# A macaron block on eight cores: five loads of up weights become three

## The chip, the cores and the metric

One Trainium2 chip, all 8 of its cores. Each core runs the same program on its own sequence of 512 tokens; nothing is exchanged between them. The time of an execution is the device time of the slowest core in microseconds (us).

## The reference

Per core, `x` is 512 x 128 in float32. Cut to what matters:

```python
x = x + 0.5 * ffn(layernorm(x))
x = x + attention(layernorm(x))        # 16 heads of 8, xpos rotation, causal softmax
x = x + 0.5 * ffn(layernorm(x))

def ffn(x):                            # D = 128, 16 experts of 64, top 2, and a shared expert of 128
    scores = softmax(x @ Wg.T)
    cw = top-2 scores, zero elsewhere
    h = act(einsum('td,edh->teh', x, W1))       # act(u, g) = u * silu(g)
    z = einsum('te,teh,ehd->td', cw, h, W2)
    return z + act(x @ Ws1) @ Ws2
```

## The kernel before

The 512 tokens are worked in two halves of 256. `n` counts the four feed-forward runs (first layer halves 0 and 1, second layer halves 2 and 3). The first projection of the feed-forward, here the up weights `w_up`, has nine chunks: chunk 0 is the shared expert, chunks 1 to 8 hold two experts each. A chunk has a `u` side and a gate side of 128 columns each, so it is 1024 bytes on each of the 128 partitions. The work goes by five units: unit 0 is chunk 0 (128 KB), units 1 to 4 are two chunks each (256 KB, 2048 bytes to a partition).

The products are made in three terms. `up_parts[0]` is the weight rounded to a short float (ScalarE, `up_high`, line 1034), `up_parts[1]` is what the rounding leaves (`up_low`: GpSimd at line 874 for units 1, 3 and 4, VectorE at line 1275 for units 0 and 2), and `xf_parts` holds the same two parts of the normalised features. `up` (line 353) issues three matmuls for a chunk and side, so a unit of two chunks takes 6 for the gate and 6 for the other side. The parts are made once and serve all four runs.

All loads are issued by SyncE, in the order written, into one queue; each has its own semaphore. The raw up weights land in `up_whole`, a view of the space that `probs_b` has later, so the profile names these loads `probs_b<-in_w_up`. The order on each engine is written out by hand. ScalarE, at the start:

```python
up_high(0)
feature_copy(0)
feature_high(0)
up_high(1)
up_high(2)
gate_exp(0)
up_high(3)
up_high(4)
gate(0, 0)
```

`feature_copy` (line 1040) and `feature_high` (line 1047) copy the transposed features of half 0; `gate_exp` is the exponential of the router's softmax; `gate` is the silu of a unit. GpSimd has `inverse_root(0)`, `up_low(1)`, `ones_values(0)`, `up_low(3)`, `up_low(4)`. TensorE fills its waits with matmuls on zeros (`keep_warm`, line 603), makes the features and the router's logits, then unit 0, two fillers, and with `gate_up(0, 1)` begins the units 1, 2, 3 and the gate side of unit 4: 42 matmuls of line 353 in a row. `gate_up` waits for the unit's low part. Behind them come the routing weights (line 334), their spreading over the hidden columns (line 344) and the down projections (line 384).

Of the kernel before, what the change touches and what calls it, by code (L numbers as in the profile page):

```python
# [37 lines left out]

UNITS = [[0]] + [[1 + 2 * i, 2 + 2 * i] for i in range(NPAIR // 2)]
NU = len(UNITS)  # L40
EARLY_DOWNS = 5
NF = 2 * NHALF
ACT_SLOTS, SPREAD_SLOTS, PRODUCT_SLOTS, HID_SLOTS = 3, 3, 5, 5
# [30 lines left out]
def build(nc, t, out):  # L74
    with ExitStack() as ctx:
# [3 lines left out]
        def sem(name):  # L79
            return ctx.enter_context(nc.semaphore(name))  # L80

        def sems(name, n):
            return [sem(f"{name}{i}") for i in range(n)]
# [3 lines left out]
        for pack, (dt, parts) in PACKS.items():  # L87
# [70 lines left out]
        up_whole = probs_b[:].rearrange("p u w h s -> p (u w h s)")[:, 0:NCH * 2 * P].rearrange("p (c h f) -> p c h f", c=NCH, h=2)  # L158
# [8 lines left out]
        s_x = sems("s_x", NHALF)  # L167
        s_first, s_sel, s_rows, s_late, s_out = (
            sem(n) for n in ("s_first", "s_sel", "s_rows", "s_late", "s_out"))
        s_up = sems("s_up", NU)  # L170
        s_downs = sems("s_downs", 2)
        s_stack = [sems(f"s_stack{h}_", NGRP) for h in range(NHALF)]
        s_warm, s_up_hi, s_zeroed, s_ones, s_table, s_rounded, s_ones_bf, s_ident, s_eye, s_cleared, s_padded, s_mask, s_mask_t, s_heads = (
# [2 lines left out]
        s_mzero = sems("s_mzero", NHALF)  # L176
        s_up_lo = sems("s_up_lo", NU)
        s_dve = sem("s_dve")
# [21 lines left out]
        def tiles(h):  # L200
            return slice(h * HT, (h + 1) * HT)
# [10 lines left out]
        def unit(n, u):  # L212
            return n * NU + u

        def pair_unit(n, u):
            return n * (NU - 1) + u - 1

# [6 lines left out]
        def hid_when(n, u):  # L224
            if u == 0:
                return s_prod, unit(n, u) + 1
            return (s_hid_dve, by_dve(n, u) + 1) if (n, u) in WEIGHTED_BY_DVE else (s_hid_pool, by_pool(n, u) + 1)
# [49 lines left out]
        def _(pe):  # L277
# [5 lines left out]
            def wait(signal, count):  # L283

                if waited.get(signal.name, 0) < count:
                    waited[signal.name] = count
                    pe.wait_ge(signal, count)

            def claim(bank, *use):

                if bank in in_bank:
                    before = in_bank[bank]
                    for signal, count in freed_by[before[0]](*before[1:]):
                        wait(signal, count)
                in_bank[bank] = use
                bank_of[use] = ps[:, bank]
                return bank_of[use]
# [69 lines left out]
            def ffn_down(n, u, bank=None, banks=None):  # L367
# [5 lines left out]
                elif u == 0:  # L373
                    claim(bank, "ffn_out", n)
                wait(s_downs[UNITS[u][-1] >= EARLY_DOWNS], 16)
                wait(*hid_when(n, u))
                final = k == NF * NU - 1
                places = [(i, j) for i in range(HT) for j in range(len(UNITS[u]))] if final else [
                    (i, j) for j in range(len(UNITS[u])) for i in range(HT)]
                for i, j in places:  # L380
# [4 lines left out]
                              hid[:, k % HID_SLOTS, j * HALF + i * P:j * HALF + (i + 1) * P], c["w_down"][:, UNITS[u][j], :],  # L385
                              start=first, stop=(u == NU - 1 and j == len(UNITS[u]) - 1), skip_group_check=True)
                    if final and (i, j) == (0, len(UNITS[u]) - 1):
# [432 lines left out]
        @block.sync  # L820
        def _(sp):
            sp.dma_start(x_all[:, tiles(0), :], x_dram[:, tiles(0), :]).then_inc(s_x[0], 16)
            sp.dma_start(up_whole[:, 0:1], t["w_up"][:, 0:1]).then_inc(s_up[0], 16)
            sp.dma_start(packs["first"][:], t["first"]).then_inc(s_first, 16)
            for u in range(1, NU):
                chunks = slice(UNITS[u][0], UNITS[u][-1] + 1)
                sp.dma_start(up_whole[:, chunks], t["w_up"][:, chunks]).then_inc(s_up[u], 16)
            sp.dma_start(x_all[:, tiles(1), :], x_dram[:, tiles(1), :]).then_inc(s_x[1], 16)
            sp.dma_start(packs["selectors"][:], t["selectors"]).then_inc(s_sel, 16)
            cut = EARLY_DOWNS * D  # L830
            sp.dma_start(packs["downs"][:, 0:cut], t["downs"][:, 0:cut]).then_inc(s_downs[0], 16)
            sp.dma_start(packs["downs"][:, cut:], t["downs"][:, cut:]).then_inc(s_downs[1], 16)
            sp.dma_start(packs["late"][:], t["late"]).then_inc(s_late, 16)

            sp.dma_start(packs["rows"][:], t["rows"].rearrange("(d h) w -> h d w", h=NH)).then_inc(s_rows, 16)

            def result(part, count):
                sp.wait_ge(s_res, count)
                sp.dma_start(out_dram[:, part, :], x_all[:, part, :]).then_inc(s_out, 16)

            result(tiles(0), NHALF + 1)
            result(slice(HT, HT + 1), NHALF + 2)
            result(slice(HT + 1, NT), NHALF + 3)
            sp.wait_ge(s_out, 16 * 3)
# [185 lines left out]
        def _(sc):  # L1030
            def up_high(u):
                chunks = slice(UNITS[u][0], UNITS[u][-1] + 1)
                sc.wait_ge(s_up[u], 16)
                nc.scalar.copy(up_parts[0][:, chunks], up_whole[:, chunks]).then_inc(s_up_hi, 1)

            def feature_copy(m):
# [76 lines left out]
            sc.wait_ge(s_table, 1)  # L1113
            nc.scalar.activation(table_out[:], table_in[:], ACT.Exp)
# [7 lines that stand above are left out]
# [500 lines left out]
```

## Time and profile before

| | us |
|---|---|
| median of 3 runs | 105.61 (105.07 to 105.84) |
| the profiled execution's own time | 105.02 |
| its span, first to last instruction, slowest core | 103.3 |
| spans of the 8 cores | 102.9 to 103.3 |
| busy in the span: TensorE, VectorE, ScalarE, GpSimd | 97.7, 76.8, 65.4, 46.1 |

The span leaves out 1.7 us that lie around the instructions. Busy shares are means over stages with different limits; what sets the end is read from the chain of work that ended last. Unless a row says otherwise, times are counted from the start of the span of core 1, the slowest. The granted TensorE clock is given as a share of 2.4 GHz.

### The profile page before, as it was taken

How to read it: one execution, taken by the hardware profiler on the slowest of the kernel's cores; microseconds unless marked ns; L12 is line 12 of the kernel's file. 1: busy time of each engine (PE TensorE's matmuls, PEld its weight loads, DVE VectorE, ACT ScalarE, POOL GpSimd, SP SyncE). 2: the span in 40 equal slices, each digit the busy share in tenths (PEclk: the TensorE clock that was granted, in tenths of full speed). 3: DMA queues.
4: the chain of work that ended last, by engine and by line, in shares of the span. 5: the costliest groups of instructions: out<-in, count | busy, mean ns of one | idle time of the engine just before them, and what ended most of it. 6: DMA issues, size and time to landing. Idle time of an engine off the chain costs nothing.

```text
span 103.3 us, 3122 instructions; the slowest of 8 cores (102.9 to 103.3 us)
## 1 busy us (share of the span) xinstructions
PE 97.7 (95%) x1226; PEld 79.3 (77%) x1226; DVE 76.8 (74%) x206; ACT 65.4 (63%) x125; POOL 46.1 (45%) x93
## 2 busy tenths in 40 slices
PE   5969999999999999999899999999999999999990
PEld 1347998999999867757766666665886999999990
DVE  5659899927667699999999898887805472876951
ACT  5147956993752162977676968969998922696100
POOL 7405954569796021162625634335186592400000
PEclk9999999999999999999999999999999999999999
DMA  2989998100000000000000000000000000000101
GB/s 53 146 198 294 327 276 200 48 0 0 0 10 0 0 0 6 3 0 6 0 6 0 0 6 0 6 0 3 6 0 0 0 6 0 0 0 0 51 6 51
DMA packets 2702, 4.42 MB, mean 43 GB/s; under 512 B 384, under 2 KB 1536, under 8 KB 2560
## 3 DMA queue, kind: packets, MB, share of 16 engines
q1 hardware_dynamic: 2688, 4.22, 16.0%
q8 instruction: 10, 0.16, 0.6%
q14 instruction: 4, 0.03, 0.1%
HBM read 3.96 MB, written 0.26 MB: 41 GB/s over the span
## 4 chain that ended last, share of the span: by engine, by line
PE 72%; DVE 16%; POOL 3%; issue 3%; DMA 3%; ACT 1%; DVEq 0%; POOLq 0%
PE ps L353 25%; PE ps L384 16%; PE ps L571 8%; DVE neg_max L1412 4%; PE ps L509 4%; PE ps L344 4%; DVE neg_max L1410 3%; DMA x_all<-in_x 3%; PE ps L460 2%; DVE neg_max L1409 2%; PE ps L395 2%; PE ps L581 2%; PE ps L323 1%; PE ps L435 1%; POOL rstd L909 1%
## 5 line engine op out<-in xcount | busy, mean ns | idle before, releaser
L353 PE MATMUL ps<-xf_parts,up_parts 128*128 128x256 f32 x216 | 30.2, 289 | 0.2 <-POOL up_parts L874 0.2
L353 PEld LDWEIGHTS ps<-xf_parts,up_parts 128*128 128x128 f32 x216 | 27.0, 189 | 0.9 <-POOL up_parts L874 0.7
L384 PE MATMUL ps<-c_downs,hid 128*128 128x128 f32 x144 | 18.0, 275 | 0.0
L1412 DVE TENSOR_REDUCE neg_max<-ps 128x2 f32<-128x768 f32 (+1 forms) x16 | 16.6, 1084 | 1.1 <-PE ps L470 1.0
L384 PEld LDWEIGHTS ps<-c_downs,hid 128*128 128x128 f32 x144 | 17.1, 192 | 0.1
L884 POOL TENSOR_TENSOR hid<-product,spread 128x512 f32<-128x512 f32 x10 | 12.7, 1279 | 8.6 <-ACT spread L1065 7.0
L1099 ACT ACTIVATE probs_b<-ps 128x1024 f32<-128x1024 f32 (+1 forms) x16 | 14.0, 921 | 2.3 <-PE ps L509 2.0
L1337 DVE TENSOR_TENSOR product<-ps,act 128x512 f32<-128x512 f32 x16 | 10.8, 686 | 3.0 <-PE ps L353 2.7
L1073 ACT ACTIVATE act<-ps 128x512 f32<-128x512 f32 (+1 forms) x20 | 10.6, 561 | 1.7 <-PE ps L353 1.7
L460 PE MATMUL ps<-stacked 32*128 32x256 f32 (+1 forms) x96 | 9.4, 317 | 0.6 <-DVE neg_max L1412 0.3
L509 PE MATMUL ps<-q_less,stacked 32*128 32x256 f32 (+1 forms) x96 | 9.5, 307 | 0.2
L460 PEld LDWEIGHTS ps<-stacked 32*128 32x128 f32 x96 | 5.9, 183 | 3.5 <-DVE neg_max L1412 1.0
L509 PEld LDWEIGHTS ps<-q_less,stacked 32*128 32x128 f32 x96 | 6.3, 183 | 2.0 <-issue 0.5
L1065 ACT COPY spread<-ps 128x512 f32<-128x512 f32 x10 | 5.9, 599 | 2.8 <-PE ps L344 2.8
L571 PE MATMUL ps<-probs_b,v_aug 128*32 128x256 f32 (+1 forms) x128 | 7.6, 358 | 0.0
L909 POOL TENSOR_TENSOR rstd<-var,minus_half 128x2 f32<-128x2 f32 x6 | 4.2, 706 | 7.4 <-DVE var L1258 7.2
L892 POOL TENSOR_SCALAR_AFFINE_SELECT probs_a<-probs_a 128x512 f32<-128x512 f32 x8 | 5.0, 636 | 4.5 <-ACT probs_a L1099 4.5
L903 POOL CAST m_parts<-neg_max 128x8 bf16<-128x8 f32 x8 | 1.8, 225 | 11.5 <-DVE neg_max L1412 6.0
L1099 ACT ACTIVATE probs_a<-ps 128x768 f32<-128x768 f32 x8 | 6.4, 810 | 0.7 <-PE ps L509 0.5
L892 POOL TENSOR_SCALAR_AFFINE_SELECT probs_b<-probs_b 128x512 f32<-128x512 f32 x8 | 4.9, 636 | 4.0 <-ACT probs_b L1099 3.9
L603 PE MATMUL ps<-probs_a 128*128 128x512 bf16 x15 | 5.3, 505 | 1.2 <-DVE probs_a L1429 1.2
L470 PE MATMUL ps<-eye_bf,mask_t 32*128 32x32 bf16 x256 | 6.2, 174 | 0.0
(116 smaller groups left out, 174.4 us busy)
## 6 DMA issues: line engine op xcount, KB each, us to landing
c_rows<-in_rows SPq DMA_DIRECT2D x1, 1026.0 KB, 13.3
probs_b<-in_w_up SPq DMA_DIRECT2D x4, 256.0 KB, 6.0
c_late<-in_late SPq DMA_DIRECT2D x1, 512.0 KB, 10.3
c_selectors<-in_selectors SPq DMA_DIRECT2D x1, 320.0 KB, 6.9
c_downs<-in_downs SPq DMA_DIRECT2D x1, 320.0 KB, 8.0
x_all<-in_x SPq DMA_DIRECT2D x2, 128.0 KB, 4.5
c_downs<-in_downs SPq DMA_DIRECT2D x1, 256.0 KB, 8.1
probs_b<-in_w_up SPq DMA_DIRECT2D x1, 128.0 KB, 3.6
```

What stands on the lines that cost most here:

```text
L353: last = mm(bank[:, i * HALF:(i + 1) * HALF], up_parts[a][:, ch, side, :], xf_parts[n][:, b, :], start=(e == 0), stop=(e == len(UP_TERMS) ...
L384: last = mm(out, hid[:, k % HID_SLOTS, j * HALF + i * P:j * HALF + (i + 1) * P], c["w_down"][:, UNITS[u][j], :], start=first, stop=(u == N ...
L460: mm(two[:, s, col:col + n], stacked[h][rows, g, at * P:(at + 1) * P], stacked[kh][rows, g, HALF:HALF + n], start=(step == 0), stop=False, ...
L470: last = mm(two[:, s, diag + b * ROWS:diag + (b + 1) * ROWS], mask_t[rows, b, :], eye_bf[rows, :], start=False, stop=True, skip_group_chec ...
L509: last = mm(two[:, s, col:col + HALF - q0], stacked[side][rows, g, HALF + j % 2 * P:HALF + (j % 2 + 1) * P], q_less[rows, g, q0:HALF], sta ...
L571: last = mm(bank[32 * hh:32 * hh + 32, q0:HALF], v_aug[kh][:, j % 2, g * GH + hh, :], probs(h, g, kh)[:, hh, col:col + HALF - q0], start=( ...
L884: nc.gpsimd.tensor_tensor(hid[:, k % HID_SLOTS, :], product[:, k % PRODUCT_SLOTS, :], spread[:, place % SPREAD_SLOTS, :], ALU.mult).then_i ...
L892: nc.gpsimd.affine_select(out=blocks, in_=blocks, compare_op=ALU.is_ge, fill=0.0, base=0, pattern=[[0, 4], [1, P]], channel_multiplier=-1) ...
L1073: nc.scalar.activation(act[:, k % ACT_SLOTS, 0:w], bank_of["gate", n, u][:, 0:w], ACT.Silu).then_inc(s_act, 1)
L1099: nc.scalar.activation(probs(h, g, side)[:, 2 * p:2 * p + 2, 0:w], bank_of["scores", h, g, side, p][:, :, 0:w], ACT.Exp).then_inc(s_p[p], 1)
L1337: v.tensor_tensor(out, bank_of["up", n, u][:, 0:w], act[:, k % ACT_SLOTS, 0:w], ALU.mult).then_inc(s_prod, 1)
L1412: v.tensor_reduce(out[:, i], two[:, :, 0:(3 + i) * P], AX.X, ALU.max, negate=True).then_inc(s_max[p], 1)
```

## The change

Units 1 and 2 are loaded by one transfer, units 3 and 4 by another. Each is 512 KB, with 4096 bytes in a row for each partition. `UP_MOVES` lists which units a transfer carries, and a unit's copy on ScalarE waits for the semaphore of the transfer that carries it. Unit 0 keeps its own. Sizes in all, the layout in memory and the order of the bytes stay.

```diff
+UP_MOVES = [[0], [1, 2], [3, 4]]
...
-        s_up = sems("s_up", NU)
+        s_up = sems("s_up", len(UP_MOVES))
...
-            for u in range(1, NU):
-                chunks = slice(UNITS[u][0], UNITS[u][-1] + 1)
-                sp.dma_start(up_whole[:, chunks], t["w_up"][:, chunks]).then_inc(s_up[u], 16)
+            for move, units in enumerate(UP_MOVES):
+                if move:
+                    chunks = slice(UNITS[units[0]][0], UNITS[units[-1]][-1] + 1)
+                    sp.dma_start(up_whole[:, chunks], t["w_up"][:, chunks]).then_inc(s_up[move], 16)
...
-                sc.wait_ge(s_up[u], 16)
+                sc.wait_ge(s_up[[u in units for units in UP_MOVES].index(True)], 16)
```

On SyncE, the queue's issues at the start of the program, before (shapes are partitions x elements of 4 bytes):

```order
L822 DMA x_all<-in_x 128x2x128
L823 DMA probs_b<-in_w_up 128x256
L824 DMA c_first<-in_first 128x48
L827 DMA probs_b<-in_w_up 128x512 x4
L828 DMA x_all<-in_x 128x2x128
L829 DMA c_selectors<-in_selectors 128x1280
```

and now:

```order
L823 DMA x_all<-in_x 128x2x128
L824 DMA probs_b<-in_w_up 128x256
L825 DMA c_first<-in_first 128x48
L829 DMA probs_b<-in_w_up 128x1024 x2
L830 DMA x_all<-in_x 128x2x128
L831 DMA c_selectors<-in_selectors 128x1280
```

Two transfers of twice the width stand where four stood, and the second half of `x` is two places nearer to the front.

On ScalarE, the first instructions with the semaphores that they wait for, before:

```order
L1034 CAST up_parts0<-probs_b 128x256 [waits s_up0]
L1040 COPY xf0<-ps 128x256 [waits s_xnt]
L1047 CAST xf_parts0<-ps 128x256 [waits s_xnt]
L1034 CAST up_parts0<-probs_b 128x512 [waits s_up1]
L1034 CAST up_parts0<-probs_b 128x512 [waits s_up2]
L1053 ACTIVATE lex,lsum<-lsh 128x16 [waits s_lsh]
L1053 ACTIVATE lex,lsum<-lsh 128x16
L1034 CAST up_parts0<-probs_b 128x512 [waits s_up3]
L1034 CAST up_parts0<-probs_b 128x512 [waits s_up4]
L1073 ACT_TABLE_LOAD
```

and now, where s_up1 is the semaphore of units 1 and 2, and s_up2 that of units 3 and 4:

```order
L1036 CAST up_parts0<-probs_b 128x256 [waits s_up0]
L1042 COPY xf0<-ps 128x256 [waits s_xnt]
L1049 CAST xf_parts0<-ps 128x256 [waits s_xnt]
L1036 CAST up_parts0<-probs_b 128x512 [waits s_up1] x2
L1055 ACTIVATE lex,lsum<-lsh 128x16 [waits s_lsh]
L1055 ACTIVATE lex,lsum<-lsh 128x16
L1036 CAST up_parts0<-probs_b 128x512 [waits s_up2] x2
L1075 ACT_TABLE_LOAD
```

The instructions stand as they stood; the copies of a pair now share one wait. The other engines' rows are the same but for their line numbers.

## Rows read from the trace of the kernel before

**Rows 1.** Spans of the cores 1 and 6, with the mean granted TensorE clock

```profile
core 1: 103.3 us, clock 1.000
...
core 6: 103.0 us, clock 1.000
```

**Rows 2.** Chain that ended last, core 1, shares of the span by engine

```profile
PE 72%; DVE 16%; POOL 3%; issue 3%; DMA 3%; ACT 1%; DVEq 0%; POOLq 0%
```

**Rows 3.** The same chain in order of time: start us, us, what

```profile
7.29 0.53 ACT up_parts L1034
...
7.88 1.28 POOL up_parts L874
...
9.21 5.30 PE ps L353 x42
```

**Rows 4.** Chain in order of time, core 6, around the load of unit 1

```profile
2.25 4.58 DMA probs_b<-in_w_up
...
6.85 0.63 ACT up_parts L1034
...
8.88 5.30 PE ps L353 x42
```

**Rows 5.** Timeline of core 1, SyncE's issues of units 1 to 4: start us, us

```profile
2.25 1.84 SPq L827 DMA_DIRECT2D probs_b<-in_w_up  x4
```

**Rows 6.** Issues of line 827, core 1: units 1 and 2 alone, then all four

```profile
DMA to landing us min/median/max: 4.7/5.3/5.8
...
DMA to landing us min/median/max: 4.7/6.0/6.4
```

**Rows 7.** Timeline of ScalarE, core 1: start us, us, engine, line, operation [idle before <-releaser]

```profile
7.17 0.63 ACT L1034 CAST up_parts<-probs_b 128x512 fp32r<-128x512 f32 x1
8.55 0.62 ACT L1034 CAST up_parts<-probs_b 128x512 fp32r<-128x512 f32 x1 [0.74 <-DMA probs_b<-in_w_up]
...
9.48 1.23 ACT L1034 CAST up_parts<-probs_b 128x512 fp32r<-128x512 f32 x2
...
10.73 1.28 ACT L1073 ACT_TABLE_LOAD   x1
```

**Rows 8.** Timeline of ScalarE, core 3, copies of units 1 and 2

```profile
6.82 0.63 ACT L1034 CAST up_parts<-probs_b 128x512 fp32r<-128x512 f32 x1
8.43 0.62 ACT L1034 CAST up_parts<-probs_b 128x512 fp32r<-128x512 f32 x1 [0.98 <-DMA probs_b<-in_w_up]
```

**Rows 9.** Core 1 by stretches: engines' busy us, then granted clock, DMA share, GB/s

```profile
7.00:8.50 1.50, 1.47 (x12) 1.34 (x12) 1.06 (x5) 0.80 (x3) 0.62 (x1) 1.00 0.85 255
...
11.50:14.00 2.50, 2.50 (x24) 2.50 (x23) 2.40 (x10) 1.88 (x4) 1.23 (x2) 1.00 0.97 318
14.00:17.00 3.00, 3.00 (x29) 2.85 (x28) 2.84 (x7) 2.03 (x5) 1.71 (x7) 1.00 1.05 231
```

**Rows 10.** DMA issues on the page: KB of one, us from issue to landing

```profile
c_late<-in_late SPq DMA_DIRECT2D x1, 512.0 KB, 10.3
```

**Rows 11.** Timeline of core 1, the other engines near the start

```profile
6.17 0.44 PE L313 MATMUL ps<-ident,xn 128*128 128x128 f32 x2 [0.82 <-DVE xn L1267]
...
8.45 0.61 PE L603 MATMUL ps<-probs_a 128*128 128x512 bf16 x2
...
9.53 0.67 DVE L1275 TENSOR_TENSOR up_parts<-probs_b,up_parts 128x512 fp32r<-128x512 f32 x1
...
10.16 2.54 POOL L874 TENSOR_TENSOR up_parts<-probs_b,up_parts 128x512 fp32r<-128x512 f32 x2 [0.92 <-ACT up_parts L1034]
...
13.63 0.19 DVE L271 TENSOR_TENSOR cw_parts<-cw_rest,cw_parts 128x32 bf16<-128x32 f32 x1
```

**Rows 12.** Timeline of core 1, weight loads ahead of the first warm-up matmuls

```profile
1.65 0.15 PEld L603 LDWEIGHTS ps<-probs_a 128*128 128x128 bf16 x1 [0.28 <-issue]
2.08 0.15 PEld L603 LDWEIGHTS ps<-probs_a 128*128 128x128 bf16 x1 [0.28 <-issue]
```

**Rows 13.** Timeline of core 1, three filler matmuls of the same 512 columns, later

```profile
37.17 0.82 PE L609 MATMUL ps<-c_selectors 128*128 128x512 bf16 x3
```

## The prediction

> **What bounds the kernel now.** I read the chain of work that ended last first. It runs over TensorE for 72% of the span [rows 2], so the question for any edit near the start is whether it moves the moment at which TensorE begins its long unbroken run. In order of time the chain of core 1 shows that moment: ScalarE's rounding copy of unit 1's up weights ends it 7.29 + 0.53 = 7.82 us, GpSimd's subtraction for the low part runs from 7.88 for 1.28 us, and TensorE starts the 42 matmuls of line 353 at 9.21 [rows 3]. The reader is to see that these three steps come one after the other and that all of them hang on unit 1, not on units 2 to 4.
>
> Next, what follows that moment. On core 1 the span is 103.3 us and the start is 9.21, which leaves 94.1 us; on core 6 the start is 8.88 and the span 103.0 [rows 1, 4], which again leaves 94.1. The 0.33 us between the two cores' starts comes out as 0.3 us of span. So nothing later takes up a difference of this kind, and I treat the start of these 42 matmuls as worth its full length at the end.
>
> Then what unit 1 waited for. On core 6 the chain has the DMA of unit 1 itself: issued at 2.25, landed 4.58 us later at 6.83, copy from 6.85 [rows 4]. On core 1 ScalarE's copy of unit 1 starts at 7.17 with no wait for a DMA named, since the copies of the features hold the engine until then; its landing was 2.25 + 4.7 = 6.95, just ahead [rows 5, 6, 7]. Unit 2 is later: the page names a wait for the DMA before its copy, which starts at 8.55 on core 1 and at 8.43 on core 3 [rows 7, 8].
>
> **The change part by part.** It removes two DMA issues from SyncE, and joins units 1 and 2 under one semaphore and units 3 and 4 under another.
>
> *The issues.* Four issues take 1.84 us of SyncE's queue [rows 5], about 0.46 each, so every later issue goes out 0.9 us sooner. I cost this at nothing. The queue's data is what is late, not its issues: unit 4, issued last of the four at 2.25 + 3 x 0.46 = 3.6, landed up to 6.4 us after issue, at 10.1 [rows 5, 6], and the transfers behind it wait for the same engines. Were this cover gone, an issue would cost 0.46 us, but no unit here lands within 4 us of its issue.
>
> *The wait of unit 1.* ScalarE's first of the four copies now waits for 512 KB instead of 256 KB. Queued behind it on ScalarE, in order, are the copy of unit 2, the exponentials of the router, the copies of units 3 and 4 and the table load ahead of the gates. For it wait GpSimd (low part of unit 1), and TensorE for that. When does the pair land? The same bytes stand ahead of its last byte as stood ahead of unit 2's last byte, so by default it lands when unit 2 did, and the copy of unit 1 starts when that of unit 2 started. The delay is then 8.55 - 7.17 = 1.38 us on core 1, and 8.43 - 6.82 = 1.61 us on core 3 [rows 7, 8]. From the start of the copy to TensorE's start there are 8.88 - 6.85 = 2.03 us on core 6 [rows 4] and 9.21 - 7.17 = 2.04 on core 1 [rows 3, 7]. New start: 8.55 + 2.04 = 10.59 on core 1, 8.43 + 2.04 = 10.47 on core 3; with the 94.1 us behind it the spans are 104.7 and 104.6.
>
> *Bounds of that landing.* Do rows of 4096 bytes move faster or slower than rows of 2048? The core took in 255 GB/s while units 1 to 3 were under way, 318 GB/s from 11.5 to 14.0 with rows of 2048 and 2560 bytes, and 231 GB/s from 14 to 17, where the late constants (512 KB in one transfer, rows of 4096 bytes, 10.3 us from issue to landing) filled the queue [rows 9, 10]. So the nearest row on rows of 4096 bytes speaks for no gain. At 231 GB/s the 524 KB take 2.27 us, at 255 they take 2.06: 0.2 us later than unit 2, a delay of 1.6 us. The other end is that the pair lands as early as unit 1 did, 6.95: the delay is nothing, since ScalarE is not free before 7.17. It cannot fall below nothing for this term, because ScalarE was not waiting for a DMA on core 1. I take a delay of 1.3 us on the slowest core: near the 1.38 of the default, with a tenth off because the lower end is further away than the upper.
>
> *Unit 2.* Its copy now follows the first one directly and ends at 8.55 + 1.24 = 9.8 instead of 9.2. VectorE's low part of unit 2 stood at 9.53 [rows 11] and moves to about 9.85 + 0.67 = 10.5. TensorE wants it twelve matmuls after the new start, at 5.30 / 42 = 0.126 us each [rows 3]: 10.59 + 1.51 = 12.1. It is hidden by 1.6 us; if that cover were gone it would cost what it is late.
>
> *The router.* VectorE's chain for the first routing weights ends at 13.63 + 0.19 = 13.8 and TensorE took them only when its 42 matmuls were over, at 9.21 + 5.30 = 14.5 [rows 3, 11]. VectorE is held up by 0.3 us, TensorE comes 1.3 us later: hidden, with more room than before.
>
> *Units 3 and 4.* The pair lands with unit 4, at 10.1, so the copy of unit 3 starts at 10.1 instead of 9.48, the two copies end at 11.3 instead of 10.7, and the table load of 1.28 us [rows 7] with the first gate behind it moves by 0.6 us. GpSimd's two subtractions, 2.54 us from 10.16 [rows 11], move to 10.8 to 13.3. TensorE wants unit 3 at 10.59 + 24 x 0.126 = 13.6 and unit 4 at 15.1; GpSimd is done with unit 3 at 12.1 and with unit 4 at 13.3. Hidden by 1.5 us. Without the shift of TensorE itself there would be only some 0.2 us of room for unit 3 (12.2 against 12.1), which is the sense in which one delay covers the other.
>
> **The sum.** The profiled execution took 105.02 us, its span is 103.3, so 1.7 us lie around it. Delay of unit 1: +1.3; issues, unit 2, router, units 3 and 4: 0. That gives a span of 104.6 and 106.3 us for such an execution. The median of the runs is 105.61, 0.6 above the profiled one; laid on it, the forecast is 106.9 us.
>
> **Rivals.** *A, the merged transfer is quick enough to hide.* If rows of twice the length moved through the queue so much better that both units land when unit 1 landed, 6.95 us, ScalarE's 7.17 stays its start and the time is 105.6, not slower; it decides where the pair lands before 7.2, and each 0.1 us beyond costs 0.1. For it: only 255 GB/s flowed here against 318 later, so there is room. Against it: 512 KB in rows of 4096 bytes got 231 GB/s [rows 9]; and landing by 6.95 asks for the second 256 KB in no time at all, when unit 2 came 1.5 us after unit 1 on core 1. Half of it (a pair at 7.8) gives 106.2. The Trainium skill (page DMA: Bandwidth & Descriptors, section Rules for kernel authors) says to coalesce many small transfers into a large one, and its section Anatomy of one DMA fits, for transfers issued from GpSimd, about 2.0 us plus the bytes at 436 GB/s. As an estimate by that page one transfer of 512 KB would take 3.2 us and be there at 5.5, which is this rival in full; the trace disagrees, as 256 KB took 4.7 us from issue [rows 6].
>
> *B, TensorE's clock falls.* The last filler matmul ends at 8.45 + 0.61 = 9.1 [rows 11], so TensorE would stand idle from 9.1 to 10.6 instead of to 9.2. The granted clock is given as 1.00 in every stretch [rows 9], though the first warm-up matmuls of 512 columns come 0.43 us apart, the pace of 1.2 GHz, against at most 0.82 / 3 = 0.27 us each later in the kernel, which only 2.4 GHz allows [rows 12, 13]. If it fell back, a 256-column matmul would take 0.21 instead of 0.126 us, up to 42 x 0.087 = 3.7 us for the whole group; half of it makes 108.7. Against it: TensorE was idle for 0.82 us ahead of its first transposes on core 1 [rows 11], and the matmuls behind ran at the usual pace, and it has worked for most of the time since.
>
> *C, units 3 and 4 become the late ones.* It decides if their pair lands more than 1.5 us later than unit 4 did, after 11.6 us; beyond that it costs one for one, some 0.5 us, 107.4. Against it: the bytes and their order are unchanged.
>
> **Chances.** Forecast with a delay of 0.8 to 1.7 us: 0.68. Rival A, whole or in part (0 to 0.7 us): 0.18. B: 0.05. C: 0.05. Something sooner than before (the 0.9 us that later issues gain reaching the end): 0.04. A measurement of this kernel tells about 1% (1.06 us) from no change. A quarter of the forecast's band lies below that, as does all of A: faster 0.03, within 1% 0.36, slower 0.61. The range runs from 105.7, which takes in most of A, to 107.7, the upper bound of the landing plus some of C.
>
> **What would show it.** In the changed kernel's trace: ScalarE's first 128x512 copy with a wait for the DMA ahead of it, starting at 8.2 to 8.6 on the slowest core; the second right behind it with none; GpSimd's subtraction 0.7 us after; the 42 matmuls of the same line starting near 10.5; and span minus that start still 94.1. Wrong would be a pair landing before 7.5, a remainder that is shorter than 94.1 (later work absorbs the delay), or matmuls of that group more than 0.126 us apart.

## The result, and the profile after

| | before | changed |
|---|---|---|
| times of the comparison, us | 105.61, 105.84, 105.07, 105.19 | 107.87, 108.86 (and 116.65, 118.89) |
| ratio to before | | 1.028, 95% interval 1.017 to 1.039 |
| profiled execution, time and span | 105.02, 103.3 | 107.87, 106.2 |

The two long executions in brackets ran with the cores 2 and 3 at 0.82 to 0.84 of the clock, which three executions of the kernel before also showed on one die (115.55 to 119.52) when it was measured beside later kernels; they are left out of the ratio, and nothing below rests on them. On before's 105.4 the ratio gives 108.3 us: slower by 2.9, where 106.9 was forecast and 107.7 was the end of the range. The ratio rests on two executions, so its interval is wide, 1.8 to 4.1 us: that the kernel is slower is clear, by how much is known less well.

The first view is the list of cores, span and mean granted TensorE clock, against [rows 1]:

```profile
core 1: 106.2 us, clock 0.984
core 2: 106.1 us, clock 0.984
core 3: 104.9 us, clock 1.000
...
core 5: 106.0 us, clock 0.984
core 6: 103.6 us, clock 1.000
core 7: 105.6 us, clock 1.000
```

Two things are to be seen. The cores now lie 2.6 us apart, where before they lay within 0.4. And on some the clock is no longer whole: 0.984 on cores 1, 2 and 5, which have the longest spans.

The chain of work in order of time (start us, us, what) of core 1, which answers to [rows 3]:

```profile
2.25 6.28 DMA probs_b<-in_w_up
...
8.55 0.63 ACT up_parts L1036
...
9.25 1.27 POOL up_parts L876
...
10.56 6.78 PE ps L354 x42
```

The load is now in the chain itself, and TensorE starts at 10.56 instead of 9.21. Up to there it is the delay that was forecast. But the same 42 matmuls take 6.78 us, where they took 5.30. The same row on core 3:

```profile
10.80 5.29 PE ps L354 x42
```

and on core 7, with its load:

```profile
2.25 7.21 DMA probs_b<-in_w_up
...
11.49 5.29 PE ps L354 x42
```

Core 7 starts 0.9 us later than core 1 and still ends 0.6 us ahead of it. The stretches of cores 1 and 3 over those matmuls (busy us by engine, then granted clock, DMA share, GB/s) say why:

```profile
10.50:14.50 4.00, 3.94 (x20) 3.94 (x21) 3.75 (x15) 2.90 (x5) 2.75 (x4) 0.57 1.10 296
```

```profile
10.80:14.50 3.70, 3.69 (x31) 3.70 (x31) 3.45 (x13) 3.22 (x6) 2.83 (x3) 1.00 1.10 271
```

Core 1's granted clock is 0.57 there: most of the stretch is at the lower level, 1.2 GHz, and TensorE gets 20 matmuls into 4.0 us where core 3 gets 31 into 3.7. What it did before is in the timeline of core 1: the last filler matmuls, which end at 7.92 + 0.60 = 8.5, and then nothing until 10.56, two microseconds.

```profile
7.92 0.60 PE L604 MATMUL ps<-probs_a 128*128 128x512 bf16 x2
...
9.72 1.33 DVE L1277 TENSOR_TENSOR up_parts<-probs_b,up_parts 128x512 fp32r<-128x512 f32 x1 [0.63 <-ACT up_parts L1036]
...
10.10 1.14 ACT L1036 CAST up_parts<-probs_b 128x512 fp32r<-128x512 f32 x2
```

Shorter stretches of core 1 show when the clock fell:

```profile
7.00:10.50 3.50, 1.53 (x10) 0.93 (x9) 2.72 (x12) 1.94 (x7) 1.25 (x2) 1.00 0.94 274
...
10.50:10.80 0.30, 0.24 (x2) 0.24 (x3) 0.30 (x1) 0.30 (x2) 0.10 (x2) 1.00 1.11 288
...
10.90:11.00 0.10, 0.10 (x3) 0.10 (x2) 0.10 (x2) 0.10 (x1) 0.10 (x1) 0.50 1.47 282
```

Through the whole idle time, and for the first 0.2 us of the matmuls, it is still given as 1.00; by 10.9 it is 0.50.

Put together for the eight cores of this execution:

| core | first of the two copies starts | TensorE idle before the 42 | 42 matmuls start | they take | span | span less start |
|---|---|---|---|---|---|---|
| 0 | 8.21 | 1.32 | 10.22 | 5.30 | 104.3 | 94.1 |
| 1 | 8.55 | 2.04 | 10.56 | 6.78 | 106.2 | 95.6 |
| 2 | 8.51 | 1.43 | 10.52 | 6.79 | 106.1 | 95.6 |
| 3 | 8.79 | 1.81 | 10.80 | 5.29 | 104.9 | 94.1 |
| 4 | 8.02 | 1.03 | 10.03 | 5.30 | 104.1 | 94.1 |
| 5 | 8.35 | 1.36 | 10.37 | 6.79 | 106.0 | 95.6 |
| 6 | 7.45 | 0.48 | 9.48 | 5.30 | 103.6 | 94.1 |
| 7 | 9.48 | 2.49 | 11.49 | 5.29 | 105.6 | 94.1 |

The last column is 94.1 us as before, or 94.1 + 1.5 where the clock fell. Nothing behind the 42 matmuls took part in the loss. The length of the idle time alone does not say where the clock falls: it fell behind 1.36, 1.43 and 2.04 us and held behind 1.32, 1.81 and 2.49.

The 42 matmuls of the cores 5 and 7, with the idle time before them in brackets:

```profile
10.37 6.79 PE L354 MATMUL ps<-xf_parts,up_parts 128*128 128x256 f32 x42 [1.36 <-POOL up_parts L876]
```

```profile
11.49 5.29 PE L354 MATMUL ps<-xf_parts,up_parts 128*128 128x256 f32 x42 [2.49 <-POOL up_parts L876]
```

The page's DMA issues (KB each, us from issue to landing), against [rows 6, 10]:

```profile
probs_b<-in_w_up SPq DMA_DIRECT2D x2, 512.0 KB, 6.8
c_late<-in_late SPq DMA_DIRECT2D x1, 512.0 KB, 11.0
```

On core 1 the first joined transfer is there at 2.25 + 6.28 = 8.53 us, the moment at which unit 2 was there before [rows 7]: its bytes moved no sooner.

### The profile page after: what moved, and what is told of

Read it like the earlier page. It is cut to its first block, busy times and chain, and to the rows that moved or that the text cites. A ratio compares the mean times of both kernels' runs of the same rounds, so it can differ in the third digit from the quotient of the medians.

```text
span 106.2 us, 3120 instructions; the slowest of 8 cores (103.6 to 106.2 us)
## 1 busy us (share of the span) xinstructions
PE 99.0 (93%) x1226; PEld 80.8 (76%) x1226; DVE 77.4 (73%) x206; ACT 65.5 (62%) x125; POOL 46.2 (44%) x93
## 2 busy tenths in 40 slices
DMA packets 2414, 4.42 MB, mean 42 GB/s; under 512 B 352, under 2 KB 1504, under 8 KB 2272
## 4 chain that ended last, share of the span: by engine, by line
PE 71%; DVE 14%; DMA 6%; POOL 2%; issue 2%; SPq 1%; ACT 1%; DVEq 0%; POOLq 0%
PE ps L354 26%; PE ps L385 15%; PE ps L572 8%; DMA probs_b<-in_w_up 6%; DVE neg_max L1414 4%; PE ps L510 4%; PE ps L345 3%; DVE neg_max L1412 3%; PE ps L461 2%; DVE neg_max L1411 2%; PE ps L396 2%; PE ps L582 2%; PE ps L324 1%; PE ps L436 1%; DVE stacked L1395 1%
## 5 line engine op out<-in xcount | busy, mean ns | idle before, releaser
L354 PE MATMUL ps<-xf_parts,up_parts 128*128 128x256 f32 x216 | 31.7, 299 | 2.0 <-POOL up_parts L876 2.0
L354 PEld LDWEIGHTS ps<-xf_parts,up_parts 128*128 128x128 f32 x216 | 28.5, 199 | 2.8 <-POOL up_parts L876 2.5
L886 POOL TENSOR_TENSOR hid<-product,spread 128x512 f32<-128x512 f32 x10 | 12.7, 1279 | 10.9 <-ACT spread L1067 7.0
```

The lines of the kernel that those rows point to most:

```text
L354: last = mm(bank[:, i * HALF:(i + 1) * HALF], up_parts[a][:, ch, side, :], xf_parts[n][:, b, :], start=(e == 0), stop=(e == len(UP_TERMS) ...
L886: nc.gpsimd.tensor_tensor(hid[:, k % HID_SLOTS, :], product[:, k % PRODUCT_SLOTS, :], spread[:, place % SPREAD_SLOTS, :], ALU.mult).then_i ...
```

## Experiments

All are compared with the kernel before on the same chip; its median there was 105.2 to 105.3 us.

**1. The wait without the joined transfer.** Four transfers as before; only the copies wait for both of a pair.

```diff
                 sc.wait_ge(s_up[u], 16)
+                if u % 2:
+                    sc.wait_ge(s_up[u + 1], 16)
```

> The four transfers of 256 KB stay as before; only ScalarE's copy of unit 1 also waits for unit 2's transfer, and that of unit 3 for unit 4's. Theory W (the shared wait is the cost, not the length of the rows or of the transfer): the 42 matmuls start 0.8 to 1.6 us later, near 10.5 us on the worst core, and about one core in three or four shows a stretch at half clock behind the idle time, as in the changed kernel: 107 to 108.5 us. Theory L (the 512 KB transfer itself lands later or more unevenly, one core at 9.48 us in the changed kernel): this kernel has its units at 7.7 to 8.6 us on all cores, no core starts after 10.7, and the time is 0.5 to 1 us below the changed kernel's.

Seven executions: 106.22, 106.23 and 106.49 us, and 107.70, 107.94, 107.99 and 108.10. In the first three every core's clock is at least 0.998; in each of the other four one or two cores have 0.984. So the times come in two groups some 1.6 us apart, and the clock of one core decides which; the median of all seven is 107.70. In the profiled execution, core 2 and core 4, chain in order of time:

```profile
2.73 5.75 DMA probs_b<-in_w_up
...
10.58 5.30 PE ps L353 x42
```

```profile
2.73 5.55 DMA probs_b<-in_w_up
...
10.37 6.79 PE ps L353 x42
```

Spans 104.7 and 106.0. No transfer is joined here, and both the late start and the slower 42 matmuls are there: theory W holds, though the falls are rarer than it said, on 7 of 56 (8 cores in 7 executions), which is one in eight and not one in three or four. Without a fall of the clock the wait costs 106.2 to 106.5 against 105.2, which is 1.0 to 1.3 us. The latest copy starts at 8.56 us, against 9.48 in the changed kernel, which is what theory L had expected for the rest.

**2. The changed kernel with TensorE kept at work.**

Seven more filler matmuls of the kind that stands there, behind the last of them:

```diff
+            keep_warm(1, bank=3)
...
+            keep_warm(1, bank=3)
```

> The changed kernel with seven more filler matmuls of 512 columns between unit 0 and unit 1's gate, about 7 x 0.22 = 1.5 us of TensorE in the time in which it was idle. Theory K (idle time brings the clock down, which costs 6.78 - 5.30 = 1.49 us on a core where it falls): every core stays at clock 1.000, the 42 matmuls last 5.30 us on all, and the time falls from 107.9 or more to 106.3 to 107.5, by the latest start alone. Rival (the clock falls for another reason, such as the load of the whole die): clocks of 0.984 remain and the time is that of the changed kernel.

106.95 us (106.72 to 107.26, ratio 1.017, 1.015 to 1.019), and no core of any of the four executions below 0.999. Theory K holds: with 7 matmuls on zeros the loss is 1.8 us instead of 2.9, and 1.4 us less than that of experiment 4, which ran on the same chip. The slowest core of the profiled execution:

```profile
2.25 6.95 DMA probs_b<-in_w_up
...
11.23 5.30 PE ps L354 x42
```

Its span is 105.3: start plus 94.1. What is left is the landing of the pair alone.

**3. The same fillers on the four transfers** of experiment 1.

> Four transfers, ScalarE's copies of units 1 and 3 wait for both of their pair, and the seven fillers stand ahead of unit 1's gate. Theory K: clock 1.000 on all cores in every run, so only the wait is left: 106.0 to 106.5, 1.0 to 1.2 us above before, and what e2_after_filled has above this (106.95) is the price of the joined transfer itself, 0.5 to 0.8 us. Rival: the same 106.9 as e2_after_filled, and the joining costs nothing of its own.

106.51 us (106.30 to 106.66), clock at least 0.999 on all cores. Here the fillers themselves set the start on the slowest core, as its chain shows:

```profile
8.68 1.96 PE ps L603 x9
10.64 5.03 PE ps L353 x42
```

so part of its 1.2 us over before is theirs, up to 0.3 by the 106.2 to 106.5 of experiment 1, and the 0.4 us between 106.51 and 106.95 is no more than a lower bound for what the joining adds.

**4. Only units 1 and 2 joined, and 5. only units 3 and 4 joined.**

```diff
-UP_MOVES = [[0], [1, 2], [3, 4]]
+UP_MOVES = [[0], [1, 2], [3], [4]]
```

```diff
-UP_MOVES = [[0], [1, 2], [3, 4]]
+UP_MOVES = [[0], [1], [2], [3, 4]]
```

> Only units 1 and 2 are joined. Theory W: all of the loss is here: 107 to 109 us, start of the 42 matmuls at 10 to 11.5 us, some cores at 0.984. If the time is nearer to before than to the changed kernel, the loss needs both joins.

> Only units 3 and 4 are joined; 1 and 2 travel alone. Theory W: unit 1's start is as before, unit 3's copy starts some 0.6 us later and is hidden: same as before within 0.3%, clock 1.000. If the joined load of units 3 and 4 mattered, the 42 matmuls would have a gap before the 25th and last more than 5.30 us.

Number 4 took 108.35 us (107.83 to 108.49, ratio 1.029, 1.027 to 1.031), the changed kernel's own loss; at least one core in each of its four executions had its clock at 0.984 or less. Number 5 missed its expectation: 105.9 us (105.77 to 106.94, ratio 1.009, 1.005 to 1.012), where no loss was expected, with no core below 0.998. Its profiled execution is the longest of the five, 106.94. The slowest core, 5 (span 105.2), timeline:

```profile
8.97 3.14 PE L354 MATMUL ps<-xf_parts,up_parts 128*128 128x256 f32 x24 [0.16 <-POOL up_parts L876]
...
10.66 1.14 ACT L1036 CAST up_parts<-probs_b 128x512 fp32r<-128x512 f32 x2 [1.79 <-DMA probs_b<-in_w_up]
11.37 2.51 POOL L876 TENSOR_TENSOR up_parts<-probs_b,up_parts 128x512 fp32r<-128x512 f32 x2 [2.36 <-ACT up_parts L1036]
...
12.70 2.43 PE L354 MATMUL ps<-xf_parts,up_parts 128*128 128x256 f32 x18 [0.58 <-POOL up_parts L876]
```

The 42 matmuls break in two behind the 24th: unit 3 landed with unit 4, and TensorE stood 0.58 us for it. That gap is not what made this core last, though. Its loads further back in the queue were late too, and the chain that ended last begins at one of them, the down weights:

```profile
4.64 12.52 DMA c_downs<-in_downs
17.17 0.14 issue
17.30 0.68 PE ps L385 x4
```

On the seven other cores the same load took 7.6 to 9.7 us. Whether the join brought this one on is not shown. The other four executions took 105.77 to 106.06, and their loss fits core 2 of the profiled one (span 104.2), whose chain runs through the joined load of units 3 and 4:

```profile
3.20 7.61 DMA probs_b<-in_w_up
...
12.86 2.42 PE ps L354 x18
```

TensorE stood 0.79 us there behind the 24th matmul, and 0.16 on core 7. That is rival C, without the cover of a late start: the second join costs 0.7 us alone. On top of the first it costs nothing, as 4 and the changed kernel take the same.

**6. Joined transfers of short rows.** Each unit's 2048 bytes land with a gap of 256 bytes behind them, so a joined transfer is made of rows of 2048 bytes.

```diff
+        UNIT, GAP = 4 * P, 64
...
-                    sp.dma_start(up_whole[:, chunks], t["w_up"][:, chunks]).then_inc(s_up[move], 16)
+                    sp.dma_start(raw_pair(units[0]), t["w_up"][:, chunks].rearrange("p (u c) h f -> p u (c h f)", u=2)).then_inc(s_up[move], 16)
```

> The changed kernel, with each unit's 2048 bytes landing in a place of its own with a gap of 256 bytes behind it, so that the two joined transfers of 512 KB are made of rows of 2048 bytes. Theory R (rows of 4096 bytes are what makes the joined loads land later and more unevenly, up to 9.48 us against 8.56 in the kernel with four transfers): units 1 and 2 are there by 8.6 us on every core and the time is that of e1_pair_wait, 106.2 to 108.1 with a clock of 0.984 in half of the runs. Theory J (being one transfer is what does it): the latest core is again after 9.0 us and the time is that of the changed kernel, 107.9 or more.

The packets of core 3 rise by 256, from 2414 to 2670: the 128 rows of the two transfers now move in two pieces each. Six executions: 106.59 and 106.71 with the clock at 0.999 or more on all cores, and 108.18 to 108.42 with one to four cores at 0.983 or 0.984. ScalarE of core 3 in the profiled one:

```profile
9.27 1.14 ACT L1046 CAST up_parts<-probs_b 128x512 fp32r<-128x512 f32 x2 [2.04 <-DMA probs_b<-in_w_up]
```

Three cores started their first copy at 9.0 us or later (9.03, 9.14, 9.27), which no core did in the profiled executions with four transfers (at most 8.56, experiment 1). The length of the rows is not what makes the landing uneven; theory R falls. In the two undisturbed executions the slowest cores had 105.0 and 104.9 us, though, which is only 0.3 above those of experiment 1, so how often the late landing comes is not settled.

**7. Units 1 and 2 joined, fillers added.**

> Units 1 and 2 in one transfer, 3 and 4 apart, and the seven fillers. Theory J (one transfer of 512 KB lands more unevenly over the cores than two of 256 KB): clock 1.000 everywhere and 106.8 to 107.1, as e2_after_filled, 0.3 to 0.6 us above e6_pair_filled with 106.5. Rival: 106.5, and what e2_after_filled has above that comes from the second joined transfer behind the first.

106.98 us (106.62 to 107.38, ratio 1.015, 1.011 to 1.019), the clock at 0.998 or more on all. It equals experiment 2, 0.5 above experiment 3, with one core's copy at 9.45 again. So the late landing comes from the first join, as theory J has it. It is not in every execution: in the profiled one of experiment 4, with the same join, the latest copy starts at 8.54.

**8 to 12. Can the same place be made quicker?** If the start of the 42 matmuls is worth its full length, an earlier low part of unit 1 should gain. In 8, VectorE makes it and GpSimd makes unit 2's; the edit on VectorE, with the reverse of it on GpSimd:

```diff
+            up_low(1)
...
-            up_low(2)
```

In 9, they share it, a chunk each (GpSimd the second, VectorE the first), and VectorE keeps unit 2's; the two ranges of chunks, GpSimd's first, and VectorE's list:

```diff
-                chunks = slice(UNITS[u][0], UNITS[u][-1] + 1)
+                chunks = slice(UNITS[u][0] + (u == 1), UNITS[u][-1] + 1)
...
-                chunks = slice(UNITS[u][0], UNITS[u][-1] + 1)
+                chunks = slice(UNITS[u][0], UNITS[u][-1] + (u != 1))
...
+            up_low(1)
```

10 is 9 with VectorE's low part of unit 2 ahead of the router's keys:

```diff
-            route_keys(0)
             up_low(2)
+            route_keys(0)
```

> The kernel before with the low parts of units 1 and 2 changing engines: VectorE makes that of unit 1 in 0.67 us, GpSimd that of unit 2 in 1.28 us. If the 42 matmuls are what the end hangs on, they start 0.6 us sooner; unit 2's low part then is ready at about 10.5, 0.4 us after TensorE wants it, and 0.2 us stay: 104.9 to 105.1. Rival: the routing chain on VectorE, 0.2 us longer ahead of the first routing weights, becomes the late one, and the time is unchanged or up to 0.3 us longer.

> The kernel before with unit 1's low part split: VectorE makes that of the first chunk, 0.34 us, and GpSimd that of the second, 0.65 us, side by side. The 42 matmuls start 0.6 us sooner. VectorE's routing chain is 0.34 us longer and ends at 14.15, TensorE wants it at 8.6 + 5.3 = 13.9: 0.3 us of the 0.6 is left, 104.8 to 104.9. Rival: two engines reading the same memory slow each other so that nothing is gained: 105.2.

> e8_split_low with VectorE's low part of unit 2 moved ahead of the router's keys. In e8_split_low TensorE waited 0.5 us ahead of unit 2, whose low part was only done at 10.8. If that wait was where the gain went, it is done here at about 9.9, the 42 matmuls run without a gap from about 8.7, and the time is 104.8 to 105.0. Rival: the routing weights, made later by VectorE, or the landing of unit 2 at up to 8.5 us take its place, and the time stays at 105.2 to 105.4.

105.7 us (ratio 1.004, 1.002 to 1.007), 105.4 (1.001, 0.999 to 1.004) and 106.04 (1.007, 1.005 to 1.009): none gains, though each was expected to, and the third is slower than the second. (One of the third's twelve executions had a core at 0.984 and took 107.88 us.) The timeline of the third on its slowest core, VectorE and TensorE:

```profile
10.36 0.26 DVE L1312 MAX8 top_keys<-keys 128x8 f32<-128x16 f32 x2
```

```profile
8.79 0.98 PE L353 MATMUL ps<-xf_parts,up_parts 128*128 128x256 f32 x6
10.67 4.58 PE L353 MATMUL ps<-xf_parts,up_parts 128*128 128x256 f32 x36 [0.91 <-DVE top_keys L1312]
```

TensorE starts early, does the six matmuls of unit 1's gate, and then waits for the router's keys: unit 1's second side takes over the PSUM bank in which the router's logits lie. Any work put ahead of the keys on VectorE holds that bank longer. Before the change the keys were done in time, so the wait was in no view. In 11 and 12 banks 1 and 7 are exchanged in the six places up to the next use, on top of 10 and of 8:

```diff
-            other_up(0, 1, bank=1)
+            other_up(0, 1, bank=7)
...
-            other_up(0, 3, bank=7)
+            other_up(0, 3, bank=1)
```

> e9_split_sooner with PSUM banks 1 and 7 exchanged in six places, so that unit 1's second side no longer takes over the bank of the router's logits. Theory G: TensorE's wait of 0.9 us behind the first 6 matmuls was for VectorE's keys, which free that bank (10.36 + 0.26 in e9_split_sooner); without it the 42 matmuls run without a gap from about 8.7, 0.5 us sooner than before, and the time is 104.6 to 104.9. Rival: the routing weights (13.6 us) or the landing of the later units are next and eat it: 105.2 or more.

> The same exchange of banks on e7_low_by_vector (VectorE makes all of unit 1's low part, GpSimd unit 2's). Theory G: 42 matmuls from about 8.6 with at most 0.1 us of gap before unit 2, 104.6 to 105.0. Rival: unchanged at 105.7.

105.13 us (104.96 to 106.56; ratio 0.997, 0.994 to 1.000) and 105.23 (0.998, 0.995 to 1.001) against 105.33 for before. The gap is gone, and the slowest core of 11 has

```profile
9.30 5.30 PE L353 MATMUL ps<-xf_parts,up_parts 128*128 128x256 f32 x42
```

so theory G's wait is shown, 0.9 us between 10 and 11 and 0.5 between 8 and 12, but the gain that both were expected to have over before is not: on this core the features were late, its first copy came at 7.56, and the slowest core decides. The best core of the same execution has a span of 102.4. Neither version is better than before by more than the measurement tells.

## Why the prediction was wrong

**The sum** had one term of 1.3 us. The forecast direction was right, and the term was right in place and size: on core 1 the start moved from 9.21 to 10.56, 1.35 us, the copy started at 8.55 exactly as unit 2's had, and experiment 1 has 1.0 to 1.3 us for the wait alone.

**The step that failed** is rival B, which I gave 5 in 100 and left out of the sum. "TensorE would stand idle from 9.1 to 10.6" was true and worse, 2.0 us on core 1, and the clock fell behind it. I argued from one gap of 0.82 us [rows 11] that a gap of 1.5 to 2 us would do no harm; the row could not bear that. I also priced it wrongly, at up to 3.7 us: the 42 matmuls took 1.49 more, because only part of them ran at the low clock. They came 6.78 / 42 = 0.161 us apart, which I had named as a sign of being wrong. By counts of cores times executions, a clock of 0.982 to 0.984 showed on 6 of 16 in the changed kernel, 7 of 32 in experiment 4, 11 of 48 in 6, 7 of 56 in 1, 1 of 96 in 10, on none of 112 with the fillers, and on none of 576 in the kernel before. One core in eight is enough to set the time, so each execution gives the fall eight chances; that multiplication was missing from mine. The Trainium skill (page TensorE: Matmul & The Clock Gate, section HAM oscillation — how this bites in real kernels) describes the mechanism, a wait for a DMA behind which the array runs at half clock. The traces here agree, with 1.00 before the gap and 0.50 behind it, though not every such wait had it: on core 7 the longest of all, 2.49 us, did not.

**"The pair lands when unit 2 did"** held on core 1 and failed on the worst one: 9.48 on core 7, against 8.55 for the latest core before. My bound of 0.2 us from the two rates was for the whole queue; the spread over cores was wider than any rate. This adds 0.4 to 0.5 us (experiment 7 less 3). The Trainium skill (page DMA: Bandwidth & Descriptors, section Why a DMA increments its semaphore by 16 and not by 1) says that the full count stands only once every engine's part has landed, so a joined transfer hands over nothing before its slowest part. That fits, but the runs do not show the single engines, and why the last part is later than that of the second of two transfers stays open. One possible reason that no experiment sets apart is that the loads behind a joined one are issued sooner and share the engines with it.

**Rival A** is refuted: the earliest pair landed at 7.43, on core 6, the others at 8.0 or later, and the longer rows brought nothing. **Rival C** was in the right place: I had found only 0.2 us of room for unit 3 without a late start, and experiment 5 shows what happens when that is used up: 0.7 us.

**The terms at nothing** were so. The issues sent earlier gained nothing that shows. The router's weights and units 3 and 4 stayed hidden, as the 42 matmuls ran without a gap wherever the clock was whole. VectorE's low part of unit 2 took 1.33 us instead of 0.67 while GpSimd was at work on unit 1's, and was done at 11.1 instead of the 10.5 that I gave, still ahead of its use at 12.1. **The remainder** of 94.1 us held on five cores to a tenth, and on the other three it holds once the 1.5 us of the clock are taken off.

Added up for the profiled execution, on its slowest core: 105.02, the wait 1.35, the clock 1.49, makes 107.86; measured 107.87. The uneven landing has no part there, as core 1 took its pair at 8.55. Over the executions the terms are 1.0 to 1.3 for the wait, 0.4 to 0.5 for the landing and 1.2 to 1.4 for the clock. They are differences between the medians of these runs, so it proves little that they come out near the measured 2.9.

## What to carry to other kernels

Where an engine chain hangs on the first piece of a load, do not join that piece to a later one: the consumer then waits for the last byte of both, and the larger transfer did not move its bytes any sooner. A wait ahead of dense matmuls is to be priced twice, once as time and once as the risk that TensorE then works at half clock, and that risk is taken by every core while only the slowest counts; here a few filler matmuls in the gap took it away. Before an engine's early work is pulled forward, list which PSUM banks the consumer takes over, since a wait that is covered today is in no profile.

## What the runs showed that I had not expected

TensorE's granted clock went from 1.00 to 0.50 after it had been idle for 2.0 us (core 1, 8.5 to 10.6), not in the idle time but some 0.3 us after the matmuls had begun again; on core 1 of experiment 6 it was at 0.50 before they began, at 11.15. On core 7 of the same execution it stayed at 1.00 behind 2.49 us, and on core 5 it fell behind 1.36; the same gap is taken differently by different cores. Five of the eight cores in that execution came through unharmed.

In the changed kernel the copy that waits for the joined 512 KB starts between 7.4 and 9.5 us on the eight cores; in the kernel before, the copy that waits for the second of two transfers of 256 KB, with the same bytes ahead, starts between 7.7 and 8.6. Rows of 2048 or 4096 bytes made no difference that showed.
